# A new order of the work inside each slot of a fused Mamba-2 and mixture-of-adapters layer

**Trace summary.** One profiled execution on the slowest core, in us unless ns is written; L12 is line 12 of the kernel. 1 busy time (PEld: TensorE's weight loads), 2 busy tenths in 40 slices (PEclk: granted clock), 3 DMA queues, 4 the chain that ended last, 5 costly groups with the idle time before them and its releaser, 6 DMA issues.

```text
span 3569.6 us, 58437 instructions
## 1 busy us (share of the span) xinstructions
PE 3336.5 (93%) x19408; PEld 2711.9 (76%) x19408; DVE 2414.4 (68%) x4287; ACT 2575.9 (72%) x4933; POOL 1749.0 (49%) x1612
## 2 busy tenths in 40 slices
PE   4889989898999999999999999999999999999996
PEld 3777777777777778887887777888777777788884
DVE  4888888888766665666656665666656666565555
ACT  3777777777777767777877677777777777777771
POOL 1666666666544444444444444444444444444443
PEclk8999999999999999999999999999999999999998
DMA  3776766766665555554555555455555555555550
GB/s 142 243 242 215 250 236 229 245 219 224 230 219 181 180 182 184 202 199 173 186 204 186 187 185 185 174 211 184 177 198 193 182 181 186 176 208 193 194 180 37
DMA packets 240169, 696.33 MB, mean 195 GB/s; under 512 B 29953, under 2 KB 67073, under 8 KB 239745
## 3 DMA queue, kind: packets, MB, share of 16 engines
q1 hardware_dynamic: 239872, 692.60, 55.7%
HBM read 577.13 MB, written 115.34 MB: 194 GB/s over the span
## 4 chain that ended last, share of the span: by engine, by line
PE 57%; DVE 13%; issue 7%; ACT 4%; POOL 4%; DMA 3%; DVEq 0%; SPq 0%; POOLq 0%; ACTq 0%
PE pA L538 25%; PE pO L602 12%; PE pW L572 5%; PE pY L561 5%; DVE conv L941 3%; DMA S<-scratch_cum 3%; PE pW L549 2%; PE pW L585 2%; DVE Wc L925 2%; PE pA L696 2%; DVE prev L962 2%; ACT S L791 1%; POOL y L1292 1%; DVE acc L1022 1%; POOL y L1287 1%
## 5 line engine op out<-in xcount | busy, mean ns | idle before, releaser
L538 PE MATMUL pA<-xT,Wc 128*128 128x512 f32 x6912 | 1719.8, 398 | 48.9 <-DVE conv L941 43.5
L538 PEld LDWEIGHTS pA<-xT,Wc 128*128 128x128 f32 x6912 | 1274.1, 189 | 328.7 <-issue 58.3
L941 DVE SCALAR_TENSOR_TENSOR conv<-pA,par,conv 128x511 f32<-128x511 f32 (+2 forms) x960 | 716.9, 747 | 192.4 <-ACT conv L750 169.8
L602 PE MATMUL pO<-Wo,gT 128*128 128x512 f32 x3072 | 789.5, 405 | 0.0
L602 PEld LDWEIGHTS pO<-Wo,gT 128*128 128x128 f32 x3072 | 568.4, 191 | 135.5 <-issue 8.6
L791 ACT ACTIVATE S<-S,tok 128x128 f32<-128x128 f32 x2048 | 628.1, 389 | 8.3
L1272 POOL TENSOR_TENSOR xw<-xdt,tok 128x384 f32<-128x384 f32 x256 | 214.7, 839 | 808.9 <-DVE xdt L987 808.9
L1296 POOL TENSOR_TENSOR gT<-y,gT 128x512 fp32r<-128x512 f32 x256 | 337.1, 1317 | 541.2 <-ACT gT L821 541.2
L1287 POOL TENSOR_TENSOR y<-y,yi 128x384 f32<-128x384 f32 x256 | 260.4, 1017 | 292.2 <-DVE yi L1005 292.1
L768 ACT ACTIVATE hsT<-conv 128x512 f32<-128x512 f32 x256 | 161.9, 632 | 316.8 <-DVE conv L941 315.5
L974 DVE TENSOR_TENSOR S<-S,Gm 128x1024 f32<-128x1024 f32 x256 | 364.5, 1424 | 0.1
(11 more groups left out here) (141 smaller groups left out, 3596.7 us busy)
## 6 DMA issues: line engine op xcount, KB each, us to landing
Wc<-scratch_wc SPq DMA_DIRECT2D x432, 512.0 KB, 3.6
S<-scratch_cum SPq DMA_DIRECT2D x256, 512.0 KB, 4.6
Wo<-scratch_wo SPq DMA_DIRECT2D x192, 512.0 KB, 3.6
scratch_wc<-Wc SPq DMA_DIRECT2D x144, 512.0 KB, 4.0
EC<-scratch_ec SPq DMA_DIRECT2D x512, 96.0 KB, 3.4
scratch_wo<-Wo SPq DMA_DIRECT2D x64, 512.0 KB, 5.3
raw<-in_wc SPq DMA_DIRECT2D x73, 256.0 KB, 3.0
base<-in_wc SPq DMA_DIRECT2D x71, 256.0 KB, 3.1
```

The costliest lines, as they stand in the source:

```text
L538: mm = pe.matmul(pA[n % 2][:, :], Wc[:, w % NW, wl, k, :], xT[:, (u // GROUPS) % 2, xl, k, :], start=(m == 0), stop=(m == 3 * KT - 1))
L602: mm = pe.matmul(pO[c][:, :], gT[:, gl, c * P:(c + 1) * P], Wo[:, q % NO, wl, :], start=(p == 0 and m == 0), stop=(p == XC - 1 and m == 2))
L941: ins = dve.scalar_tensor_tensor(out=conv[:, t % 2, s:], in0=pA[n % 2][:, 0:SEQ - s], scalar=tap_of(kind, q, TAPS - 1 - s), in1=conv[:, t ...
```

**Timings so far.**

- median of 3 runs: 3560.92 us (3560.01 to 3567.84)
- the profiled execution: 3571.44 us, span 3569.6 us
- TensorE (PE) busy: 3336.5 us, 93%
- VectorE (DVE) busy: 2414.4 us, 68%
- ScalarE (ACT) busy: 2575.9 us, 72%
- GpSimd (POOL) busy: 1749.0 us, 49%
- chain that ended last: PE 57%, DVE 13%, issue 7%, ACT 4%, POOL 4%, DMA 3%

**Reference program.**

```python
proj = layernorm(x) @ in_proj_w.T
gate, xBC, dt = proj[..., :INTER], proj[..., INTER:INTER + CONV], proj[..., INTER + CONV:]
xBC = silu(depthwise_conv(xBC, conv_w) + conv_b)        # 4 taps along the tokens
hs, Bm, Cm = split(xBC)                                 # heads; B and C are shared by 16 heads
dt = softplus(dt + dt_bias); cum = cumsum(dt * A)       # inside a chunk
y_intra = (Cm Bm^T * exp(cum_i - cum_j) * mask * dt_j) @ hs          # inside a chunk
states  = sum_j dt_j * exp(cum_last - cum_j) * Bm_j hs_j             # one for each chunk
prev    = scan(exp(cum_last) * s + states)                           # across chunks
y = y_intra + (Cm * exp(cum)) @ prev + D * hs
g = y * silu(gate)
g = g * rsqrt(mean(g * g, in a group) + EPS) * norm_w
x = x + layernorm(g @ out_w.T)
x = x + layernorm(adapter_layer(layernorm(x)))
```

**Modification.** On every engine the steps of a slot are put in another order. TensorE's slot was project x, turn, within, across, extra, output, project gate, carry; it becomes project x, within, turn, extra, output, across, project gate, carry. The rounding of the gated y (`hi`), its rest (`lo`) and its square move to the next slot. On VectorE the convolution of x comes ahead of `inherit`, the product with the decay that reads what `across` made. The turn of B uses bank pY in place of pW and comes after the scores. B and C are projected a slot earlier. The decay blocks (`load_cum`) are loaded ahead of the projection weights.

```diff
--- before.py
+++ after.py
@@ -35,6 +35,7 @@
 DT, DL, NEG = range(NARR)
 NW, NO, NRAW = 6, 3, 8
 SS = (CH - 1) * P
+SCORE = 5
 SOFT = 11
@@ -159,10 +160,10 @@
             return 0 <= q < NPAIR
         def b_slot(u):
-            return XC * (u - 1) + 4 if u > 0 else -12
+            return XC * (u - 1) + 3 if u > 0 else -12
         def c_slot(u):
-            return XC * (u - 1) + 5 if u > 0 else -11
+            return XC * (u - 1) + 4 if u > 0 else -11
         extra = {}
         for u in range(UNITS):
@@ -463,12 +464,6 @@
                             load_raw(n)
                     if BS <= k + 1 < NPAIR:
                         load_wo(k + 1)
-                    for n in brought[k]:
-                        if not is_split(*w_by[n]):
-                            load_wc(n)
-                    for n in brought[k - 1] if k - 1 in brought else []:
-                        if is_split(*w_by[n]):
-                            store_wc(n)
                     if 0 <= k < BS:
                         store_wo(k)
                     if k == BS:
@@ -482,6 +477,12 @@
                         load_ec(0)
                     if k >= 0 and is_pair(k + 3):
                         load_cum(k + 3)
+                    for n in brought[k - 1] if k - 1 in brought else []:
+                        if is_split(*w_by[n]):
+                            store_wc(n)
+                    for n in brought[k]:
+                        if not is_split(*w_by[n]):
+                            load_wc(n)
                     if k >= 0 and is_pair(k + 1):
                         load_ec(k + 1)
                     if k in at["x_load"] and at["x_load"][k] >= CH:
@@ -554,8 +555,10 @@
                     pe.wait_ge(xdt_ok, q + 1)
                     if q > 0:
                         pe.wait_ge(y_ok, q)
-                    if q % XC == XC - 1:
+                    if q % XC == SCORE + 1:
                         pe.wait_ge(gm_ok, min(q // XC + 2, UNITS))
+                    if q % XC == SCORE + 2:
+                        pe.wait_ge(bt_ok, min(q // XC + 2, UNITS))
                     for c in range(CH):
                         for h in range(2):
                             mm = pe.matmul(pY[h * HD:(h + 1) * HD, c * P:(c + 1) * P],
@@ -614,22 +617,22 @@
                                        start=True, stop=True)
                     mm.then_inc(ones_mm, 1)
-                def turn_b(u):
-                    pe.wait_ge(xdt_ok, XC * u + 1)
-                    if u > 0:
-                        pe.wait_ge(yi_ok, XC * u)
-                    for c in range(CH):
-                        mm = pe.transpose(pW[:, c * P:(c + 1) * P], BT[:, c * P:(c + 1) * P], ident[:, :])
-                    mm.then_inc(bt_mm, 1)
-
                 def score(u):
                     pe.wait_ge(silued, conv_at["c", u] + 1)
                     if u > 0:
-                        pe.wait_ge(y_ok, XC * u - 1)
+                        pe.wait_ge(y_ok, XC * (u - 1) + SCORE + 1)
                     for c in range(CH):
                         part = slice(c * P, (c + 1) * P)
                         mm = pe.matmul(pY[:, part], BT[:, part], CT[:, u % 2, part], start=True, stop=True)
                     mm.then_inc(score_mm, 1)
+
+                def turn_b(u):
+                    pe.wait_ge(gm_ok, u + 1)
+                    if u > 0:
+                        pe.wait_ge(y_ok, XC * (u - 1) + SCORE + 2)
+                    for c in range(CH):
+                        mm = pe.transpose(pY[:, c * P:(c + 1) * P], BT[:, c * P:(c + 1) * P], ident[:, :])
+                    mm.then_inc(bt_mm, 1)
                 def turn_x(n):
                     m = item_at["pt", n]
@@ -702,13 +705,10 @@
                     u, p = divmod(k, XC)
                     if is_pair(k + 2):
                         project("x", k + 2)
+                    if is_pair(k):
+                        within(k)
                     if is_pair(k + 1):
                         turn(k + 1)
-                    if is_pair(k):
-                        within(k)
-                        across(k)
-                    if 0 < k <= NPAIR and p == 0:
-                        sum_squares(u - 1)
                     if extra_of(k):
                         project(*extra_of(k))
                     if k in at["pd"]:
@@ -731,14 +731,18 @@
                         turn_f(at["ft"][k])
                     if is_pair(k - 1):
                         output(k - 1)
-                    if is_pair(k + 1) and p == XC - 1:
-                        turn_b(u + 1)
+                    if is_pair(k):
+                        across(k)
+                    if 0 < k <= NPAIR and p == 0:
+                        sum_squares(u - 1)
                     if is_pair(k + 2):
                         project("g", k + 2)
                     if is_pair(k + 1):
                         carry(k + 1)
-                    if p == XC - 2 and -2 <= k and u + 1 < UNITS:
+                    if p == SCORE and u + 1 < UNITS and k >= -3:
                         score(u + 1)
+                    if p == SCORE + 1 and u + 1 < UNITS and k >= -2:
+                        turn_b(u + 1)
             @block.scalar
             def _(act):
@@ -812,7 +816,7 @@
                     act.wait_ge(bt_mm, u + 1)
                     if u > 0:
                         act.wait_ge(states, XC * u)
-                    act.activation(Bt[:, :, :].rearrange("p c n -> p (c n)"), pW[:, :], ACT.Copy).then_inc(bt_ok, 1)
+                    act.activation(Bt[:, :, :].rearrange("p c n -> p (c n)"), pY[:, :], ACT.Copy).then_inc(bt_ok, 1)
                 def hi(q):
                     act.wait_ge(g_ok, q + 1)
@@ -880,6 +884,12 @@
                     u, p = divmod(k, XC)
                     if is_pair(k + 1):
                         silu_gate(k + 1)
+                    if is_pair(k - 1):
+                        hi(k - 1)
+                    if p == SCORE + 2 and u + 1 < UNITS and k >= -1:
+                        copy_bt(u + 1)
+                    if is_pair(k - 1) and p == 0:
+                        square(k - 1)
                     if is_pair(k + 2):
                         decay_lag(k + 2)
                         first_tap("x", k + 2)
@@ -890,25 +900,22 @@
                         exp_gap(at["weigh"][k])
                     if k in at["soft_3"]:
                         ln_soft(at["soft_3"][k])
+                    if k in at["pr"]:
+                        exp_dl(at["pr"][k])
                     if is_pair(k + 2):
                         silu("x", k + 2)
                     if extra_of(k):
                         first_tap(*extra_of(k))
                     if k in at["pt"]:
                         hi_x(at["pt"][k])
-                    if k in at["pr"]:
-                        exp_dl(at["pr"][k])
                     if k in at["fl"]:
                         copy_lowT(at["fl"][k])
                     if k in at["ft"]:
                         copy_xT(at["ft"][k])
+                    if is_pair(k - 1) and p != 0:
+                        square(k - 1)
                     if 0 <= k + 1 < BS:
                         hi_o(k + 1)
-                    if is_pair(k):
-                        hi(k)
-                        square(k)
-                    if is_pair(k + 1) and p == XC - 1:
-                        copy_bt(u + 1)
                     if extra_of(k):
                         silu(*extra_of(k))
                     if k in at["pq"]:
@@ -945,6 +952,8 @@
                 def mask_score(u):
                     dve.wait_ge(score_mm, u + 1)
+                    if u > 0:
+                        dve.wait_ge(s_ok, XC * u)
                     dve.tensor_tensor(Gm[:, :, :], pY[:, :].rearrange("p (c i) -> p c i", c=CH),
                                       mask[:, :].unsqueeze(1).broadcast_to([P, CH, P]), ALU.mult).then_inc(gm_ok, 1)
@@ -1194,23 +1203,22 @@
                 dve.wait_ge(par_in, 64)
                 for k in SLOTS:
                     u, p = divmod(k, XC)
-                    if is_pair(k + 1) and p == XC - 1:
-                        mask_score(u + 1)
                     if is_pair(k):
                         advance(k)
                     if is_pair(k + 1):
                         scores(k + 1)
-                        scale_x(k + 1)
+                    if p == SCORE + 1 and u + 1 < UNITS and k >= -2:
+                        mask_score(u + 1)
                     if is_pair(k):
                         skip(k)
+                    if is_pair(k + 1):
+                        scale_x(k + 1)
+                    if is_pair(k + 2):
+                        convolve("x", k + 2)
+                    if is_pair(k):
                         inherit(k)
                     if 0 < k <= NPAIR and p == 0:
                         mean_squares(u - 1)
-                    if 8 < k <= NPAIR + 1 and p == 1:
-                        accumulate(u - 1, 2)
-                        accumulate(u - 1, 3)
-                    if is_pair(k + 2):
```

(22 more changed lines are left out.)

**After the run.** Change in run time: -1.0%.

The changed kernel takes 3524.97 us (3521.60 to 3528.12, 4 runs) against 3560.47 us before: 35.5 us less, ratio 0.9897 (95% interval 0.9879 to 0.9915). The time lies in the forecast range, but the forecast gain was 90 us.

The account below looks back on a forecast made before the run. TensorE was taken to bound the kernel nearly everywhere, so only its idle time could be won. From 3561 us, 118 us of waits were taken off and 28 us put back, giving 3471 us, range 3420 to 3535.

Parts of the forecast that it names:

- the side: Whole kernel: faster by over 0.2%, chance 0.88; within 0.2% 0.04; slower 0.08.
- 118 us of TensorE's waits: TensorE: the turn's wait for the state and the product across chunks' wait for the scaling almost vanish.
- 28 us that come back: Early stage, slots with an extra projection: VectorE reaches the next state about 1 us late; 25 to 30 us stay.
- decay blocks arrive earlier: Loads of the decay blocks: named as an effect of the change, with no time given.
- the convolution waits stay as they are: TensorE's projections: their 43.5 us of waits for a convolution to free a bank do not change.
- The two waits that were to vanish, 117.6 us: TensorE: the turn's 73.8 us for bank pW and the product across chunks' 43.8 us for the scaling almost vanish.
- putting the in-chunk product (1 us) ahead of the turn: TensorE's slot: the in-chunk product, about 1 us, goes before the turn, whose 73.8 us wait should almost vanish.
- Its own rows: Profile before, while weights are split: TensorE busy 356.97 of 400 us, VectorE 334.30.

**Why the prediction got the side right and the reasons wrong.**

The prediction was a gain of 118 us of TensorE's waits, less 28 us that come back, so 3471 us. Measured was 3524.97 us, 35.5 us less than before. That the side and the range were met is luck: they were met by a part that stood in no sum, while the new order of the slot, on which the sum rests, gained nothing by itself.

**What made the kernel faster was a part that the forecast gave no price.** It says that "decay blocks arrive earlier" and puts nothing in the sum for it, and it says "the convolution waits stay as they are". The kernel before with only the loads reordered took 3516.23 us against 3560.48, 44 us less, somewhat more than the whole change gained; the change with the loads' order put back took 3572.35 us, slower than the kernel before by 0.3%. The order of the loads is the main cause of the measured gain. One queue issues all loads in order, and the last weight load of a slot waits for a buffer that a projection frees; in a slot read in the trace, the decay block behind it had its buffer free 7.8 us before it was issued. ScalarE waited 124.7 us in all for such blocks (17.0 us after), its first taps and thus the convolutions came late, and projections waited 43.5 us for them (10.6 us after). With the loads alone reordered these two waits were 7.1 and 10.1 us. The row of the convolution waits was read as VectorE's lateness; one step further back stood a load.

**The two waits that were to vanish, 117.6 us.** The product across chunks lost its wait for the scaling (VectorE's product of the turned block with dt), 43.8 to 2.9 us, as forecast. The turn's wait for the state did not: 73.8 to 72.9 us, with 51.7 us of it in the first 64 slots. The step that failed is that putting the in-chunk product (1 us) ahead of the turn gives VectorE the time it lacks. In the first 64 slots VectorE is busy 85% of the time (772.9 of 906.8 us in the trace), with two or three weight roundings ahead of each new state, so what TensorE no longer waits for in one place it waits for in another: its waits in that stage add up to 91.3 us before and 87.4 us after, and the stage took 901.4 and 906.8 us. With most of these roundings cut to an eighth of their columns, the turn's wait there fell from 51.7 to 16.9 us, and the stage to 829.6 us.

**What "comes back" was too small, and its cause is half open.** The forecast took 28 us, called half of the early stage's idle time, because the product with the decay (inherit) now waits for the later product across chunks and holds up VectorE's tail. Its own rows show 43 us of idle time in 400, which over the 900 us of that stage makes some 97, so half of it would be near 48 us. The mechanism is in part seen: in the first 64 slots VectorE idled 48.0 us for the product across chunks, against 27.4 us before. But only 22.7 us of the turn's 51.7 us of waits come behind an inherit that had waited; the other 29.0 come behind one that had not, as in a slot with a turn's wait of 3.22 us, where the convolution ran from 338.52 to 340.82 us and inherit followed at 340.74 us. With only the product across chunks put back behind the turn, the whole kernel took 3704.02 us but these slots 887.2 us, with 2.7 us of turn's waits, 73.5 us of waits for the scaling, and VectorE busy only 687.7 us for the same work, since less of it ran beside GpSimd. So that VectorE's load sets this stage is shown; how much of it comes of the late inherit, and how much of what runs beside GpSimd, is not.

**A new wait was not seen.** The masked scores are VectorE's mask times the products of B and C, made anew for each unit of eight slots. With the change the in-chunk product waits for them once a unit, in a slot where VectorE reaches the masking only behind the state and the product of the old scores. That wait took 43.4 us, up to 4.92 us at a time, and eight of them fall in the early stage, where TensorE's time at half clock rose from 23.9 to 68.3 us (from 100 to 1000 us of the trace). With a second buffer for the masked scores, and the masking first in VectorE's slot, the kernel took 3484.83 us. So this one dependency cost 40 us, nearly half of the 90 that were forecast, and more than the change gained as a whole. It is all in the diff: the wait on `gm_ok` moves to another slot in `within`, and `mask_score` gets a wait for `s_ok` and a place behind the old scores. The forecast went through the waits of the profile before, and a wait that the change brings is not in it.

**The new order of the slot by itself** is thus worth nothing as written: 10 us slower without the loads' order, and 9 us slower with it (3524.97 against 3516.23 us, of two sets of runs; the ratios' intervals, 0.9879 to 0.9915 and 0.9859 to 0.9892, overlap, so this second one is not certain). Freed of the masks' wait it is worth about 31 us (3484.83 against 3516.23). Not all of it is where the forecast looked: the 41.8 us of waits of the product across chunks that it takes away all lie in the first 64 slots, which became 19.3 us shorter (898.8 to 879.5), and the later slots became 20.8 us shorter (2460.5 to 2439.7), for a reason that was not sought. The turn's wait is still 79.0 us there; no run that gained took it away with all the work in place.

**The end of the kernel.** After VectorE's last product with D the kernel takes 74.2 us with the change and 67.7 us before, in the traces. The last two output products wait 3.02 and 5.69 us, where the kernel before had one wait of 3.7 us. GpSimd and TensorE with the change:

```profile
3456.42 1.27 POOL L1304 TENSOR_TENSOR gT<-y,gT 128x512 fp32r<-128x512 f32 x1
...
3457.79 5.46 PE L605 MATMUL pO<-Wo,gT 128*128 128x512 f32 x12 [5.69 <-issue]
```

The last output product starts 0.10 us after GpSimd has made the rest of the gated y (`lo`), one of the steps that the change moves to the next slot. That the later split is the cause is read from this order, and was not tried alone.

**What to carry to other kernels.**

Where one queue issues loads for several consumers, look at which load has a free buffer and stands behind one that waits; moving it ahead is cheap, and alone it gave 44 us, more than the whole change. Follow a wait back past the engine that it names, here from TensorE to the convolution, to the first tap, to a load. And before pricing a new order by the waits it takes away, list each new wait in the diff with the instruction that releases it and what stands ahead of that one in its own engine's order: a single semaphore, reached once in eight slots, cost 40 us, partly through the lower clock behind it.

**What the runs showed of the hardware.**

VectorE's product of the scores (two SBUF inputs, 128x1024) takes 1.22 us where GpSimd is idle, and 2.04 us on average beside a GpSimd operation (with the change). Its mean rose from 1424 to 1993 ns, 145.7 us over 256 slots, since it now runs beside a GpSimd operation in 243 of them, not in 79; in the slot shown that is the rest of the gate, which the change moved. GpSimd and VectorE after the change:

```profile
2203.21 1.29 POOL L1304 TENSOR_TENSOR gT<-y,gT 128x512 fp32r<-128x512 f32 x1
...
2203.35 2.23 DVE L983 TENSOR_TENSOR S<-S,Gm 128x1024 f32<-128x1024 f32 x1
```

The Trainium skill, "SBUF — State Buffer", section "SBUF: two separate sides", says that VectorE with two SBUF inputs and GpSimd share a pair of ports as a lock, and that the second to come is held for the whole instruction of the first. The trace agrees to 0.14 us: GpSimd's operation started first and ends at 2204.50 us, and VectorE's, 1.22 us long alone, ends 1.08 us later, at 2205.58. This was the largest shift of work in the profile. In the late stage, where nearly all of it fell (from 235.7 to 372.5 us of VectorE's time for this tile), TensorE's waits became shorter all the same and the stage 53 us shorter. In the first 64 slots, where VectorE has little room, the weight roundings too are longer beside a GpSimd operation: 1.38 us on average, against 0.42 us alone.
